# Graph attention scoring: the products of u and the absolute difference, four of 512 columns per group or two of 1024

## The chip, the cores and the metric

The kernel runs on one core of a Trainium2 chip. The metric is the time of one execution on the device in microseconds (us); several runs are made and the median is told. Beside them one further execution is profiled, and everything that is said of single instructions comes from that one. The engines are called as the profile calls them: PE (matrix products), DVE (vector), ACT (scalar), POOL (GpSimd) and SP (sync).

## What is computed

A layer of graph attention on 2500 nodes and 40000 edges with 8 heads of 64 values, followed by a mixture of experts. The change lies in the score of an edge, which for each head is

```python
diff = hr_dst - hr_src
score = s_src + s_dst + jnp.einsum('hed,hd->he', diff, a_dif) \
      + jnp.einsum('hed,hd->he', jnp.abs(diff), a_abs) \
      + jnp.einsum('hed,hd->he', hr_src * hr_dst, a_prd)
alpha = jax.nn.leaky_relu(score, negative_slope=ALPHA)
```

The scores go through a softmax over the edges of a source node, and then weigh the messages that are summed for it. The kernel needs no product of `hr_src` and `hr_dst`: it takes hr_src * hr_dst as half of (hr_src² + hr_dst² − diff²). What is left for the edge is the sum over d of |diff| · (a_abs − ½ a_prd · |diff|); the rest is linear and comes from small tables. With ab = |diff| and u = a_abs − ½ a_prd · ab, the product u · ab is what the change is about.

## The kernel before

The program has stages: projections and a sort of the edges, scoring, summing of messages, routing and experts. They follow one another, and no message is summed before all scores are there.

Scoring (`score_edges`, from line 679) works on 84 groups (`G`) of four tiles of 128 edges. Fourteen groups make a strip of scores (`STRIPS`), and there are six strips. A group n goes through these steps:

- POOL gathers the rows of the target nodes with four indirect DMAs (L765), five groups ahead at most. For group n + 5 it waits until PE has turned all of group n.
- DVE makes the one-hot matrix of the source nodes (`one_hot`, L783).
- PE fetches the source rows of tile t with three matmuls into one of three PSUM banks, and a small fourth one (`fetch`, L935 and L939). The last one tells DVE that the tile is there (`gathered`).
- DVE subtracts (`subtract`, L790), a tile of 512 columns at a time: "differences" below. Difference t frees a PSUM bank for a later fetch.
- PE turns chunk c of the group's four tiles (`turn`, L948, four transposes). It waits for the fourth difference of the group.
- ACT makes ab from the turned chunk (L1009) and u from ab (L1011): `weigh`, chunk after chunk.
- DVE multiplies u by ab in place (`times`, L794), once for each of the four chunks: "products" below.
- PE reduces the products over d with eight matmuls (`reduce`, L967). It waits once, before the first, for all four products of the group (semaphore `vr`).

Each engine takes its instructions in the order in which they are written, so the order is set by three loops over n. In turn n PE does fetch 0 of group n, turn 0 of group n − 1, fetch 1, turn 1, fetch 2, turn 2, then the reduction of group n − 2, then fetch 3 and turn 3. In turn n DVE does difference 0 of group n, product 3 of group n − 2, difference 1, the one-hot matrix of group n + 1, product 0 of group n − 1, difference 2, product 1, difference 3, a small sum (`sum_lin`, L798), product 2 and a small addition (`add_lin`, L807). At the end of some turns DVE has more: in six of them a scan (`lead_penalties`, L823 and L825, after groups 9 to 14), and after each of the first five strips four turns with one operation each (`strip_scores`: L835, the scan L838, L840, L842). In turns 2 to 8 `penalties` (L814) stands at the beginning.

Of the kernel before, what the change touches and what calls it, by code (L numbers as in the profile page):

```python
# [10 lines left out]
ALU = mybir.AluOpType  # L11
# [10 lines left out]
CH = F // P  # L22
# [5 lines left out]
G = Q // GT  # L28
# [650 lines left out]
def score_edges(nc, k, sem, a, table_d, both_d, local_d, he_d, early_d):  # L679
# [9 lines left out]
    with ExitStack() as ctx:  # L689
        s = Space(nc, ctx)  # L690
        half = 2 * CH * LC
        ab, uv = (k["rows"][:, n * half:(n + 1) * half].rearrange("p (r c j) -> p r c j", r=2, c=CH) for n in range(2))
# [29 lines left out]
        abr, ur, vr, red, extras = sem("abs_ready"), sem("u_ready"), sem("v_ready"), sem("reduced"), sem("extras_ready")  # L722
# [55 lines left out]
        def on_vector(dve):  # L778
            link = k["dve_chain"].on(dve)
            mark = k["dve_chain"].mark  # L780
            def one_hot(n):
                dve.wait_ge(locs[n % LRING], 16 * (n // LRING + 1))
                dve.tensor_scalar(hot[:, n % 2, :], spread[:, n % LRING, :], k["line"][:, :], None, ALU.is_equal).then_inc(hots, 1)  # L783

            def subtract(n, t):
                if t == 0:
                    dve.wait_ge(got[n % RING], 16 * GT * (n // RING + 1))
                dve.wait_ge(gathered, GT * n + t + 1)
                row = rows_of(n)[:, t, 0:F]
                dve.tensor_tensor(row, row, gs_ps[:, use(n, t) % 3, :], ALU.subtract).then_inc(dready, 1)  # L790

            def times(n, c):
                dve.wait_ge(ur, CH * n + c + 1)
                dve.tensor_tensor(uv[:, n % 2, c, :], uv[:, n % 2, c, :], ab[:, n % 2, c, :], ALU.mult).then_inc(vr, 1)  # L794

            def sum_lin(n):

                dve.tensor_reduce(lin_sum[:, :, :], lin_ps[:, n % 2, 0:GT * 3 * HEADS].rearrange("p (t i h) -> p t h i", t=GT, i=3),  # L798
                                  AX_X, ALU.add).then_inc(lin_summed, 1)

            def add_lin(n):

                tg, st = order[n]
                if tg >= 2 and st == 0:
                    dve.wait_ge(red, STRIPS * (tg - 1))
                dve.wait_ge(lin_summed, n + 1)
                dve.tensor_tensor(extra[:, tg % 2, :, :, st, :], lin_sum[:, :, :].rearrange("p t (c h) -> p t c h", c=CH),  # L807
                                  rows_of(n)[:, :, F:TW].rearrange("p t (c h) -> p t c h", c=CH), ALU.add).then_inc(extras, 1)

            def penalties(t):  # L810
                n = t + PICK_AT
                width = LC if t < TG else 1
                dve.wait_ge(picked, t + 1)
                dve.tensor_scalar(pen[:, t * LC:t * LC + width], gs_ps[:, (use(n, 0) - 1) % 3, 0:width], -1.0, BIG,  # L814
                                  ALU.add, ALU.mult).then_inc(dready, 1)

            def lead_penalties(tg):

                lo, hi = tg * LC, (tg + 1) * LC
                if tg == 0:  # L820
                    dve.wait_ge(dready, use(TG + PICK_AT, 0))
                    mark(dve.memset(lead[:, 0:1], 0.0))
                    link(dve.tensor_tensor_scan(lead[:, 1:hi], pen[:, 1:hi], pen[:, 1:hi], 0.0, ALU.min, ALU.min))  # L823
                else:
                    link(dve.tensor_tensor_scan(lead[:, lo:hi], pen[:, lo:hi], pen[:, lo:hi], lead[:, lo - 1:lo], ALU.min, ALU.min))  # L825
                if tg == TG - 1:
                    mark(dve.tensor_tensor(ends[:, 0:1], lead[:, L - 1:L], pen[:, 0:1], ALU.add))
                    link(dve.tensor_tensor(ends[:, 2:3], lead[:, L - 1:L], pen[:, L:L + 1], ALU.add))
# [17 lines left out]
            inside = lambda n: 0 <= n < G  # L846
            for n in range(G + 2):
                if 0 <= n - PICK_AT <= TG:
                    penalties(n - PICK_AT)
                if n < G:  # L850
                    subtract(n, 0)
                if inside(n - 2):
                    times(n - 2, 3)
                if n < G:
                    subtract(n, 1)
                if n + 1 < G:
                    one_hot(n + 1)
                if inside(n - 1):
                    times(n - 1, 0)
                if n < G:  # L860
                    subtract(n, 2)
                if inside(n - 1):
                    times(n - 1, 1)
                if n < G:
                    subtract(n, 3)
                    sum_lin(n)
                if inside(n - 1):
                    times(n - 1, 2)
                if n < G:
                    add_lin(n)  # L870
                if 0 <= n - LEAD_AT < TG:
                    lead_penalties(n - LEAD_AT)
                for step in range(4):
                    if n >= STRIPS + 4 + step and (n - 4 - step) % STRIPS == 0 and n - 4 - step < G:
                        strip_scores((n - 4 - step) // STRIPS - 1, step)
# [34 lines left out]
        def on_tensor(pe):  # L910
# [41 lines left out]
            def reduce(n):  # L952
                tg, st = order[n]
                if st == 0 and tg >= 1:
                    pe.wait_ge(kept, tg)
                column = slice(30 - 2 * st, 62 - 2 * st)
                final = st == STRIPS - 1
                if final:
                    pe.wait_ge(extras, n + 1)
                    for t in range(GT):  # L960
                        pe.matmul(sc_ps[:, t * P:(t + 1) * P],
                                  extra[:, tg % 2, t, :, :, :].rearrange("p c s h -> p (c s h)"), k["ident"][:, :],
                                  start=False, stop=False, skip_group_check=True)
                for c in range(CH):
                    if n == G - 1 or c == 0:
                        pe.wait_ge(vr, CH * n + (c + 1 if n == G - 1 else CH))
                    last = pe.matmul(sc_ps[32 * c:32 * (c + 1), :], heads[:, column], uv[:, n % 2, c, :],  # L967
                                     start=(st == 0), stop=final, tile_position=(0, 32 * c), skip_group_check=True)
                last.then_inc(red, 1)
# [32 lines left out]
        def on_scalar(act):  # L1002
# [30 lines left out]
            act.copy(att[:, 0:GT, :, :, :].rearrange("p t c s h -> p (t c s h)"), d_ps[:, (TG - 1) % 2, :]).then_inc(att_kept, 1)  # L1033

        return dict(sync=on_sync, gpsimd=on_gpsimd, scalar=on_scalar, tensor=on_tensor, vector=on_vector)


# [1013 lines left out]
```

## Time and profile before

| | |
|---|---|
| runs | 1494.44, 1491.74, 1491.33 us; median 1491.74 |
| the profiled execution | 1492.95 us, with a span of 1491.2 us from its first to its last instruction |
| busy over the span | PE 1292.0 us (87%), DVE 1092.2 (73%), POOL 754.1 (51%), ACT 733.6 (49%) |
| scoring | first fetch at 214.6 us, last at 756.9 us |
| products (L794) | 336 instructions of 128x512, mean 683 ns |
| differences (L790) | 204 and 132 instructions of 128x512, mean 681 ns |
| u and ab on ACT | 336 each, mean 814 and 582 ns |

The rows of the timeline give the start of an instruction in us from the start of the span, its length, engine and line, what it writes and reads, and how many are merged; in brackets stands the idle time of the engine before it and what ended it, where that is told. The ends of matmuls are modelled. A group that the chapter below calls plain is one at whose turn DVE has no additional operation.

### The profile page before, as it was taken

Reading aid. Unit: us, or ns where it says so; the run is one execution under the profiler, and the core shown is the slowest. Engines: PE = TensorE matmul, PEld = TensorE weight load, DVE = VectorE, ACT = ScalarE, POOL = GpSimd, SP = SyncE. Lnnn points to the kernel's source line nnn. Section 1 sums busy time; section 2 is a strip of 40 time slices with the busy share of each in tenths; the row PEclk is TensorE's granted clock in tenths of the full one; section 3 lists DMA queues with packets and bytes.
Section 4 is the critical chain, followed back from the end, with each engine's and each line's share of the span. In section 5 each row is a group of like instructions: output and inputs, shape, how many; then the busy total and the mean of one; then the engine's idle time right before and its main releaser. Section 6 shows DMA issues by size and latency. Waiting matters only on the chain. (4 is left out here: it accounts for less than half of the span.)

```text
span 1491.2 us, 23860 instructions
## 1 busy us (share of the span) xinstructions
PE 1292.0 (87%) x6804; PEld 826.3 (55%) x6805; DVE 1092.2 (73%) x2258; ACT 733.6 (49%) x1237; POOL 754.1 (51%) x858
## 2 busy tenths in 40 slices
PE   6999967999999999999967797888897856999995
PEld 2555534555555555555536576666675733777762
DVE  8998876999989898998989576676675776112116
ACT  5555415888888888888851000000000172555541
POOL 1201035767666666666536665655665501455651
PEclk9999978999999999999987898998988965999998
DMA  9233358888888888888837877767876137343478
GB/s 240 91 114 140 128 182 251 274 267 269 289 263 278 268 273 282 269 279 275 260 99 224 262 232 231 262 222 230 260 226 212 57 126 244 116 135 128 135 246 312
DMA packets 141701, 322.60 MB, mean 216 GB/s; under 512 B 30163, under 2 KB 46279, under 8 KB 141595
## 3 DMA queue, kind: packets, MB, share of 16 engines
q0 software_dynamic: 62816, 212.87, 45.6%
q1 hardware_dynamic: 74524, 103.15, 20.5%
q10 hardware_dynamic: 4256, 5.24, 1.0%
q8 instruction: 58, 0.95, 0.3%
q14 instruction: 47, 0.39, 0.1%
HBM read 255.27 MB, written 65.93 MB: 215 GB/s over the span
## 5 line engine op out<-in xcount | busy, mean ns | idle before, releaser
L1315 PE MATMUL m_ps<-msg,hot 128*128 128x260 f32 x1344 | 335.1, 407 | 59.6 <-issue 54.9
L1315 PEld LDWEIGHTS m_ps<-msg,hot 128*128 128x128 f32 x1344 | 272.3, 203 | 122.4 <-issue 78.6
L1152 POOL DMA_INDIRECT rows<-he_d,target x234 | 231.7, 990 | 137.6 <-DVE msg L1233 70.2
L935 PE MATMUL gs_ps<-room,hot_t 128*128 x1008 | 278.2, 386 | 6.0 <-DVE hot_t L783 3.7
L1011 ACT ACTIVATE rows<-rows,raw_a 128x512 f32<-128x512 f32 x336 | 273.6, 814 | 11.2
L1009 ACT ACTIVATE rows<-d_ps 128x512 f32<-128x512 f32 x336 | 195.6, 582 | 101.9 <-PE d_ps L948 49.6
L794 DVE TENSOR_TENSOR rows<-rows 128x512 f32<-128x512 f32 x336 | 229.3, 683 | 15.6 <-ACT rows L1011 8.7
L1233 DVE TENSOR_TENSOR msg<-rows,room 128x512 f32<-128x512 f32 x336 | 211.8, 683 | 0.8
L765 POOL DMA_INDIRECT x_sb<-table_d,target x150 | 149.9, 999 | 101.6 <-PE d_ps L948 70.6
L1169 ACT COPY room<-m_ps 128x520 f32<-128x520 f32 x20 | 11.8, 592 | 371.7 <-PE m_ps L1315 276.6
L790 DVE TENSOR_TENSOR x_sb<-x_sb,gs_ps 128x512 f32<-128x512 f32 x204 | 138.8, 681 | 33.4 <-PE lin_ps L939 13.3
L935 PEld LDWEIGHTS gs_ps<-room,hot_t 128*128 128x128 bf16 x1008 | 92.7, 99 | 121.1 <-issue 78.8
L948 PE MATMUL d_ps<-ident,x_sb 128*128 128x128 f32 x816 | 132.1, 285 | 23.1 <-DVE x_sb L790 20.6
L1767 DVE TENSOR_TENSOR y<-y_ps,b_sb 128x512 f32<-128x512 f32 x47 | 32.5, 691 | 158.4 <-PE y_ps L1706 158.4
L1243 DVE TENSOR_TENSOR hot<-iota,local 128x512 f32<-128x512 f32 x84 | 58.1, 691 | 114.8 <-remote 64.3
L765 POOL DMA_INDIRECT rows<-table_d,target x99 | 100.6, 1016 | 57.4 <-PE d_ps L948 36.1
L948 PEld LDWEIGHTS d_ps<-ident,x_sb 128*128 128x128 f32 x816 | 87.2, 143 | 57.5 <-DVE x_sb L790 21.8
L790 DVE TENSOR_TENSOR rows<-rows,gs_ps 128x512 f32<-128x512 f32 x132 | 89.9, 681 | 11.1 <-PE lin_ps L939 7.7
L967 PE MATMUL sc_ps<-rows,heads 128*32 128x512 f32 x672 | 91.6, 605 | 5.6 <-issue 4.4
L1695 PE MATMUL h_ps<-xt,up_w 128*128 128x128 f32 x752 | 94.6, 281 | 0.0
L948 PE MATMUL d_ps<-ident,rows 128*128 128x128 f32 x528 | 84.1, 282 | 9.5 <-DVE rows L790 6.6
L1695 PEld LDWEIGHTS h_ps<-xt,up_w 128*128 128x128 f32 x752 | 90.8, 197 | 0.5 <-issue 0.5
(342 smaller groups left out, 1779.8 us busy)
## 6 DMA issues: line engine op xcount, KB each, us to landing
rows<-early_d SPq DMA_DIRECT2D x84, 256.0 KB
early_d<-x_sb SPq DMA_DIRECT2D x51, 256.0 KB
x_sb<-local_d SPq DMA_DIRECT2D x84, 128.0 KB
early_d<-rows SPq DMA_DIRECT2D x33, 256.0 KB
table_d<-rows POOLq DMA_DIRECT2D x10, 520.0 KB, 3.3
both_d<-rows POOLq DMA_DIRECT2D x10, 520.0 KB, 4.4
he_d<-he SPq DMA_DIRECT2D x20, 256.0 KB, 2.0
both_d<-he SPq DMA_DIRECT2D x20, 256.0 KB, 2.3
```

The lines of the kernel that those rows point to most:

```text
L765: pool.indirect_dma_start(home_of(n)[:, t * TW:HOME if wide else (t + 1) * TW], None, both_d if wide else table_d, bass.IndirectOffsetOnAx ...
L790: dve.tensor_tensor(row, row, gs_ps[:, use(n, t) % 3, :], ALU.subtract).then_inc(dready, 1)
L794: dve.tensor_tensor(uv[:, n % 2, c, :], uv[:, n % 2, c, :], ab[:, n % 2, c, :], ALU.mult).then_inc(vr, 1)
L935: pe.matmul(gs_ps[:, use(n, t) % 3, :], h, hrs[:, bass.ds(blk, 1), piece, :].rearrange("p a f -> p (a f)"), start=(piece == 0), stop=(piec ...
L948: last = pe.transpose(d_ps[:, c % 2, t * P:(t + 1) * P], rows_of(n)[:, t, c * P:(c + 1) * P], k["ident"][:, :])
L967: last = pe.matmul(sc_ps[32 * c:32 * (c + 1), :], heads[:, column], uv[:, n % 2, c, :], start=(st == 0), stop=final, tile_position=(0, 32 ...
L1009: act.activation(ab[:, j, c, :], d_ps[:, c % 2, :], ACT.Abs).then_inc(abr, 1)
L1011: act.activation(uv[:, j, c, :], ab[:, j, c, :], ACT.Identity, bias=raw[:, 0, c:c + 1], scale=raw[:, 1, c:c + 1]).then_inc(ur, 1)
L1152: pool.indirect_dma_start(g[:, r, t, :, :, :].rearrange("p c h d -> p (c h d)"), None, he_d, bass.IndirectOffsetOnAxis(ap=k["target"][:, q ...
L1233: dve.tensor_tensor(msgs[:, r, t, :, :, 0:D], g[:, n % ROWS, t, :, :, :], bcast(weight, 3, D), ALU.mult).then_inc(made, 1)
L1315: last = pe.matmul(m_ps[:, bass.ds(slot[t], 1), j, 0:HEADS // 2 * HW].rearrange("p a f -> p (a f)"), hot[:, r, t, :], halves[:, r, t, j, : ...
L1695: last = pe.matmul(h_ps[:, j, h * P:(h + 1) * P], up_w[:, j, c, h * P:(h + 1) * P], xt[:, j, c, :], start=(c == 0), stop=(c == CH - 1))
```

## The change

A product covers two chunks: `times(n, c)` works on chunks c and c + 1, 1024 columns, and waits for the second u of the pair. Products 2 and 3 of group n − 2 stand where product 3 stood, products 0 and 1 of group n − 1 where product 2 stood; nothing stands between differences 1, 2 and 3 but the one-hot matrix. The semaphore of the products counts two for a group, and the wait of PE's reduction changes with it.

```diff
             def times(n, c):
-                dve.wait_ge(ur, CH * n + c + 1)
-                dve.tensor_tensor(uv[:, n % 2, c, :], uv[:, n % 2, c, :], ab[:, n % 2, c, :], ALU.mult).then_inc(vr, 1)
+
+                dve.wait_ge(ur, CH * n + c + 2)
+                dve.tensor_tensor(uv[:, n % 2, c:c + 2, :], uv[:, n % 2, c:c + 2, :], ab[:, n % 2, c:c + 2, :],
+                                  ALU.mult).then_inc(vr, 1)
...
                 if n < G:
                     subtract(n, 0)
                 if inside(n - 2):
-                    times(n - 2, 3)
+                    times(n - 2, 2)
                 if n < G:
                     subtract(n, 1)
                 if n + 1 < G:
                     one_hot(n + 1)
-                if inside(n - 1):
-                    times(n - 1, 0)
                 if n < G:
                     subtract(n, 2)
-                if inside(n - 1):
-                    times(n - 1, 1)
                 if n < G:
                     subtract(n, 3)
                     sum_lin(n)
                 if inside(n - 1):
-                    times(n - 1, 2)
+                    times(n - 1, 0)
                 if n < G:
                     add_lin(n)
...
                 for c in range(CH):
-                    if n == G - 1 or c == 0:
-                        pe.wait_ge(vr, CH * n + (c + 1 if n == G - 1 else CH))
+                    if c == 0 or n == G - 1 and c == 2:
+                        pe.wait_ge(vr, 2 * n + (c // 2 + 1 if n == G - 1 else 2))
```

How this moves the instructions on DVE is seen in one turn with a scan (L825 before, L827 now), from the end of the turn before: `src_rows` is the wait for a fetched tile, `u_ready` that for u, `dve_chain` DVE's own. Before:

```order
L825 SCALAR_TENSOR_TENSOR lead<-pen,lead 128x512
L790 TENSOR_TENSOR x_sb<-x_sb,gs_ps 128x512 [waits src_rows,rows_in2,dve_chain]
L794 TENSOR_TENSOR rows<-rows 128x512 [waits u_ready]
L790 TENSOR_TENSOR x_sb<-x_sb,gs_ps 128x512 [waits src_rows]
L783 TENSOR_SCALAR hot_t<-x_sb,line 128x512 [waits locals_in1]
L794 TENSOR_TENSOR rows<-rows 128x512 [waits u_ready]
L790 TENSOR_TENSOR x_sb<-x_sb,gs_ps 128x512 [waits src_rows]
L794 TENSOR_TENSOR rows<-rows 128x512 [waits u_ready]
L790 TENSOR_TENSOR x_sb<-x_sb,gs_ps 128x512 [waits src_rows]
L798 TENSOR_REDUCE lin_sum<-lin_ps 128x32
L794 TENSOR_TENSOR rows<-rows 128x512 [waits u_ready]
L807 TENSOR_TENSOR extra<-lin_sum,x_sb 128x16x2 [waits lin_summed]
```

And the same turn now, with the lines of the changed file (product L795, sum L800, addition L809):

```order
L827 SCALAR_TENSOR_TENSOR lead<-pen,lead 128x512
L790 TENSOR_TENSOR x_sb<-x_sb,gs_ps 128x512 [waits src_rows,rows_in2,dve_chain]
L795 TENSOR_TENSOR rows<-rows 128x1024 [waits u_ready]
L790 TENSOR_TENSOR x_sb<-x_sb,gs_ps 128x512 [waits src_rows]
L783 TENSOR_SCALAR hot_t<-x_sb,line 128x512 [waits locals_in1]
L790 TENSOR_TENSOR x_sb<-x_sb,gs_ps 128x512 [waits src_rows] x2
L800 TENSOR_REDUCE lin_sum<-lin_ps 128x32
L795 TENSOR_TENSOR rows<-rows 128x1024 [waits u_ready]
L809 TENSOR_TENSOR extra<-lin_sum,x_sb 128x16x2 [waits lin_summed]
```

The two products between differences 1, 2 and 3 are gone; from difference 3 to the end of the product behind the next difference 0 there are two products of 1024 columns where two of 512 stood.

On PE the order stays as it was. The place that waits for the products is this one, in the changed file (turn 2, reduction, fetch 3; `v_ready` is the semaphore `vr`):

```order
L946 MATMUL d_ps<-ident,rows 128x128 [waits abs_ready,diff_ready]
L946 MATMUL d_ps<-ident,rows 128x128 x3
L965 MATMUL sc_ps<-rows,heads 32x512 [waits v_ready,strip_kept]
L965 MATMUL sc_ps<-rows,heads 32x512 x3
L933 ISA [waits diff_ready,hot_ready]
L933 MATMUL gs_ps<-room,hot_t 128x512
```

Nothing moved here, but the reduction still stands ahead of fetch 3, and its wait is now fulfilled by the second wide product of its group.

## Rows read from the trace of the kernel before

**Rows 1.** Busy time of each engine in scoring: us, PE, PEld, DVE, ACT, POOL, clock, DMA

```profile
260.00:765.00 505.00, 477.23 (x3243) 263.12 (x3240) 464.43 (x911) 428.77 (x648) 312.33 (x304) 1.00 0.83 263
```

**Rows 2.** Waits in the same stretch: us in total, times, longest us

```profile
DVE x_sb L790 <- PE lin_ps L939: 12.3, 23, 1.7
...
PE d_ps L948 <- DVE x_sb L790: 10.5, 30, 1.3
```

**Rows 3.** Timeline of DVE over a turn with a scan

```profile
311.18 0.67 DVE L790 TENSOR_TENSOR x_sb<-x_sb,gs_ps 128x512 f32<-128x512 f32 x1
311.78 0.24 DVE L798 TENSOR_REDUCE lin_sum<-lin_ps 128x32 f32<-128x96 f32 x1
311.95 0.67 DVE L794 TENSOR_TENSOR rows<-rows 128x512 f32<-128x512 f32 x1
...
312.65 1.27 DVE L825 TENSOR_TENSOR_SCAN lead<-pen,lead 128x512 bf16<-128x512 bf16 x1
313.95 0.69 DVE L790 TENSOR_TENSOR rows<-rows,gs_ps 128x512 f32<-128x512 f32 x1
314.56 0.68 DVE L794 TENSOR_TENSOR rows<-rows 128x512 f32<-128x512 f32 x1
...
317.29 0.68 DVE L794 TENSOR_TENSOR rows<-rows 128x512 f32<-128x512 f32 x1
317.89 0.67 DVE L790 TENSOR_TENSOR rows<-rows,gs_ps 128x512 f32<-128x512 f32 x1
```

**Rows 4.** Timeline of PE over the same turn: turn 2, reduction, fetch 3

```profile
314.22 0.63 PE L948 MATMUL d_ps<-ident,x_sb 128*128 128x128 f32 x4
315.30 1.06 PE L967 MATMUL sc_ps<-rows,heads 128*32 128x512 f32 x8 [0.44 <-issue]
316.30 0.82 PE L935 MATMUL gs_ps<-room,hot_t 128*128 x3
316.95 0.18 PE L939 MATMUL lin_ps<-lins,hot_t 128*128 x1
```

**Rows 5.** Groups of instructions from 60 to 765 us: busy us, mean ns, idle

```profile
L794 DVE TENSOR_TENSOR rows<-rows 128x512 f32<-128x512 f32 x336 | 229.3, 683 | 15.6 <-ACT rows L1011 8.7 <-issue 6.8
...
L513 DVE TENSOR_TENSOR sq<-sq,a_all 128x1024 f32<-128x1024 f32 x10 | 12.2, 1224 | 0.4 <-DVE key_turn_in L531 0.2
...
L825 DVE TENSOR_TENSOR_SCAN lead<-pen,lead 128x512 bf16<-128x512 bf16 x5 | 6.4, 1270 | 0.0
...
L835 DVE SCALAR_TENSOR_TENSOR al<-al 128x512 f32<-128x512 f32 x5 | 3.4, 684 | 0.0
```

**Rows 6.** Timeline of DVE over a plain turn

```profile
670.93 0.69 DVE L790 TENSOR_TENSOR rows<-rows,gs_ps 128x512 f32<-128x512 f32 x1
...
673.00 0.69 DVE L794 TENSOR_TENSOR rows<-rows 128x512 f32<-128x512 f32 x1
...
677.10 0.69 DVE L790 TENSOR_TENSOR x_sb<-x_sb,gs_ps 128x512 f32<-128x512 f32 x1 [0.34 <-PE lin_ps L939]
```

**Rows 7.** Timeline of PE over that plain turn and the one before

```profile
667.78 0.18 PE L939 MATMUL lin_ps<-lins,hot_t 128*128 x1
...
670.22 0.18 PE L939 MATMUL lin_ps<-lins,hot_t 128*128 x1
...
671.67 0.66 PE L948 MATMUL d_ps<-ident,rows 128*128 128x128 f32 x4
...
673.96 0.18 PE L939 MATMUL lin_ps<-lins,hot_t 128*128 x1
...
674.55 1.07 PE L967 MATMUL sc_ps<-rows,heads 128*32 128x512 f32 x8
...
676.21 0.18 PE L939 MATMUL lin_ps<-lins,hot_t 128*128 x1
```

**Rows 8.** Timeline of DVE: fourth differences of groups 60 and 65

```profile
614.65 0.69 DVE L790 TENSOR_TENSOR x_sb<-x_sb,gs_ps 128x512 f32<-128x512 f32 x1 [0.33 <-PE lin_ps L939]
...
646.21 0.69 DVE L790 TENSOR_TENSOR x_sb<-x_sb,gs_ps 128x512 f32<-128x512 f32 x1
```

## The prediction

> **What bounds scoring now.** I first read the busy times of the scoring stretch [rows 1]. Over 505 us at full granted clock PE is busy 477, DVE 464 and ACT 429 us: two engines are above 90%, and neither fills the time. Such a stage is a ring of waits, and a shorter instruction is worth something only where it lies on the part of the ring that arrives last. So next come the waits [rows 2]: DVE's differences wait for PE's fetches and PE's turns wait for DVE's differences. Each is late for the other at some point of a turn. Then I walk through two kinds of turn in the timelines, always from the fourth difference of one group to the fourth of the next, because turn 0 of PE starts right behind it.
>
> *A turn with a scan.* From fourth difference to fourth difference it takes 317.89 − 311.18 = 6.71 us, and DVE goes from one instruction to the next all the way [rows 3]. The scan takes 313.95 − 312.65 = 1.30 of it, so DVE's own work for a plain group is 5.41. In the same turn PE waits too: after turn 2 it stands idle 0.44 us and starts the reduction at 315.30, just behind the end of the product that DVE started at 314.56 and finished at 315.24 [rows 3, 4]. Fetch 3 stands behind the reduction on PE, 1.65 us from its start to the last small matmul at 316.95, which ends at 317.13 [rows 4]. DVE takes up the fourth difference only at 317.89, because it still has products to do. The wait for the products has 0.76 us of slack today.
>
> *A plain turn.* It takes 677.10 − 670.93 = 6.17 us [rows 6], more than DVE's 5.41. The difference at 677.10 follows 0.34 idle us that end with PE's fetch [rows 6]. PE in turn started its turn 0 at 671.67, when the difference from 670.93 was done [rows 6, 7]. One thing matters for later. The small matmul of fetch 3 started at 676.21 and ends by the model at 676.39, but DVE was released only at 677.10. In the turn before, it started at 670.22 and the difference at 670.93. Counted from the small matmul of fetch 2 (667.78 and 673.96), fetch 3 comes at +2.44 and +2.25, but the difference at +3.15 and +3.14 [rows 6, 7]. The release keeps its time although fetch 3 moved by 0.19. So something other than fetch 3's own end sets it, and fetch 3 has some 0.7 us of slack in a plain turn.
>
> **The change, part by part.**
>
> *336 products become 168.* A product of 512 columns lasts 683 ns [rows 5], and DVE starts its next instruction 317.89 − 317.29 = 0.60 us after it [rows 3]. The only product of 1024 columns of the same kind lasts 1224 ns [rows 5]. With the same overlap of 0.08 it holds DVE for 1.14 us. A pair thus costs 1.14 in place of 1.20, a group 0.12 less, 84 groups 10.1 us of DVE time. Bounds for the interval of the wide product: no less than 0.60, as a half of it takes that; no more than 1.30, as the scan does. I take 1.14, the row of the same operation and size.
>
> By the Trainium skill, page "Perfetto Trace Analysis", section "Optimizing Scalar/DVE Operations", a DVE operation on SBUF carries about 60 ns of access overhead, and larger operations help "if the engine is saturated"; 168 operations fewer would be 10.1 us by that figure, an estimate from the page. The rows' overlap gives the same saving, so what is open is only whether DVE is saturated where it counts.
>
> *The products that go from between the differences.* Differences 2 and 3 can start earlier. In a plain turn difference 3 waits for PE already, so this gives nothing there. In a turn with a scan it would give time only if PE were early, and PE is what gets later, as follows.
>
> *The reduction's wait.* PE's reduction needs all products of its group, the last of which stands behind difference 0. From a fourth difference to the end of that product DVE had two narrow products; now it has two wide ones, each 1.224 − 0.683 = 0.54 longer [rows 5]. The end moves by 1.08. Queued behind this wait on PE are fetch 3, turn 3 and the next fetch; waiting for fetch 3 is DVE's own fourth difference. u is no obstacle in these rows, since each product in them starts without a gap [rows 3, 6].
>
> - Turn with a scan: products end 315.24 + 1.08 = 316.32, reduction at 316.38, fetch 3 ends at 317.13 + 1.08 = 318.21, fourth difference at 318.23 instead of 317.89 [rows 3, 4]. The ring is 7.05 us, **0.34 longer**, although DVE's work is 0.12 shorter; DVE idles in front of difference 3. Without the scan the same ring is 7.05 − 1.30 = 5.75.
> - Six scans of the leading penalties, one in each of six turns (five rows of L825 and one of L823 before them [rows 5]): 6 × 0.34 = 2.0 us.
> - After each of five strips come four turns with one operation each: three of about 684 ns [rows 5], which with the scan's hand-over of 0.03 hold DVE 0.71, and one scan. New rings: 5.75 + 0.71 = 6.46 three times, 7.05 once, and a plain one of 6.17 behind them: 32.60 us. Today those five turns take 646.21 − 614.65 = 31.56 [rows 8]. So +1.04 for each block, **5 × 1.04 = 5.2 us**.
> - Plain turns: the product at 673.00 would start 0.54 later and end at 673.00 + 0.54 + 1.22 = 674.76; the reduction would start at 674.82 instead of 674.55 [rows 6, 7], 0.27 later. Fetch 3 then ends at 676.39 + 0.27 = 676.66, before the release at 677.10. Lower bound 0, as the slack covers it; upper bound 0.27 a turn, if the release moves along with fetch 3. I take 0.04: turn 3 follows fetch 3, would end at about 677.14, just past the release, and starts POOL's next gathers. Some 38 turns are plain (84 less 6 scans, 25 in blocks, 7 with penalties, the first and last two, and those that end a strip): **1.5 us**, bounds 0 and 10.3.
> - Turns with penalties have about half a us more: 5.75 + 0.5 = 6.25 against some 6.17, nothing to count. ACT's work does not change; ACT learns of the reduction later but waits for one two groups back. DMAs are neither added nor moved; SP's and POOL's queues keep their order, and POOL waits for turns, whose delay is in the terms above.
>
> The sum: 2.0 + 5.2 + 1.5 = **8.7 us more**. Against the profiled execution of 1492.95 us (1.75 above its span) that is 1501.65. The median of the runs lies 1.2 below that execution, so the forecast for the median is 1491.7 + 8.7 = **1500.4 us**.
>
> The same page and section of the Trainium skill also says that where DVE is not saturated but causes bubbles on other engines, breaking instructions up may let work complete sooner; the change does the opposite, and the 0.44 us in front of the reduction [rows 4] are such a bubble in this trace.
>
> **The rivals.**
>
> - *Faster: DVE sets the pace, and its saving counts.* Then 84 × 0.12 = 10.1 us go: 1481.6. For it speaks that DVE has no gap in a turn with a scan [rows 3] and is 92% busy [rows 1]. Against it: plain turns wait for PE [rows 6], and where DVE is full, PE waits for the products at the same time [rows 4]. The point that decides is which of two comes last at the fourth difference. In the turn with a scan DVE would be ready for it at 317.89 − 0.12 = 317.77, and PE's fetch 3 at 318.21 by the walk above. If PE comes 0.44 us earlier than I have it, DVE decides and the turn gets shorter. Chance 0.13.
> - *No change.* The wide product costs about 0.97, so that the new ring equals the old turn of 6.71 with a scan (7.05 − 2 × 0.17); or the releases of PE that come late anyway swallow the later fetch 3 in the heavy turns too. 1491.7. For it: the slack of 0.7 in plain turns. Against: in the turn with a scan, 0.76 of slack is set against 1.08 of delay. Chance 0.13.
> - *Slower still: the release moves with fetch 3.* If the 0.7 us by which it lags are a fixed delay behind fetch 3 in plain turns, each of 38 loses 0.27 and not 0.04: 1500.4 + 38 × 0.23 = 1509.1. Against it: the release that kept its time while fetch 3 moved by 0.19 [rows 6, 7]. Chance 0.14.
>
> **How the numbers follow.** The forecast has 0.60. A measurement of this kernel can tell about 0.2%, or 3 us, from no change. The forecast and the third rival are slower by more than that: 0.74. The second is the same: 0.13. The first is faster: 0.13. The range leaves out the faster case and what goes beyond the third rival: 1488.5 to 1510.
>
> **What the changed profile would show.** Products: 168 of about 1224 ns. A turn with a scan at about 7.05 us from fourth difference to fourth difference, with idle time on DVE ahead of that difference, ended by PE, where there is none now. PE's idle time ahead of the reduction above 1 us in such turns, and the reduction starting right behind a wide product. Plain turns still near 6.17. Scoring longer by 8 to 9 us, later stages as long as before. The prediction is wrong in its main step if turns with a scan get shorter than 6.71, if the reduction is not waiting for a product there, or if plain turns lose 0.2 us or more each.

## The result and the profile after

The changed kernel takes 1500.07 us (median of 10 runs, 1499.24 to 1506.29) against 1491.25 (10 runs, 1489.76 to 1498.31): 1.006 times as long, 95% interval 1.0044 to 1.0076. 1500.4 was forecast. The profiled execution of the changed kernel took 1503.62 us with a span of 1501.9, 10.7 longer than the span before.

The page of the changed kernel, costliest groups: the wide product and the reduction. Behind the bar stand busy us, mean ns, and the idle time ahead of the group with what ended it.

```profile
L795 DVE TENSOR_TENSOR rows<-rows 128x1024 f32<-128x1024 f32 x168 | 204.5, 1218 | 2.8 <-ACT rows L1009 2.8
...
L965 PE MATMUL sc_ps<-rows,heads 128*32 128x512 f32 x672 | 90.5, 604 | 33.2 <-DVE rows L795 21.1
```

The products went from 229.3 to 204.5 us [rows 5], and DVE's busy time over the whole span fell from 1092.2 to 1082.3. PE's idle time ahead of the reduction is now 33.2 us, and most of it ends with a wide product.

Busy time in scoring of the changed kernel, the columns of [rows 1]:

```profile
260.00:773.00 513.00, 470.66 (x3248) 264.03 (x3248) 454.15 (x750) 432.68 (x649) 325.91 (x304) 1.00 0.84 259
```

PE 471 and DVE 454 us of 513, where it was 477 and 464 of 505 [rows 1]. Both engines are less busy, and the clock is granted in full in both: the time went into waits. In the same stretch the waits are (us in total, times, longest):

```profile
DVE x_sb L790 <- PE lin_ps L937: 28.9, 39, 1.3
...
PE sc_ps L965 <- DVE rows L795: 19.2, 33, 1.3
...
PE d_ps L946 <- DVE x_sb L790: 4.7, 11, 0.5
```

DVE's wait for fetches has more than doubled [rows 2]. The reduction's wait for products, 0.8 us in total before, is now 19.2. The wait of PE's turns for differences has halved.

DVE's timeline over the turn with a scan that answers to [rows 3]:

```profile
313.54 0.69 DVE L790 TENSOR_TENSOR x_sb<-x_sb,gs_ps 128x512 f32<-128x512 f32 x1 [0.40 <-PE lin_ps L937]
...
317.46 1.22 DVE L795 TENSOR_TENSOR rows<-rows 128x1024 f32<-128x1024 f32 x1
318.60 0.68 DVE L790 TENSOR_TENSOR rows<-rows,gs_ps 128x512 f32<-128x512 f32 x1
...
319.53 0.67 DVE L790 TENSOR_TENSOR rows<-rows,gs_ps 128x512 f32<-128x512 f32 x1
320.60 0.69 DVE L790 TENSOR_TENSOR rows<-rows,gs_ps 128x512 f32<-128x512 f32 x1 [0.40 <-PE lin_ps L937]
```

And PE's over the same turn, answering to [rows 4]:

```profile
316.79 0.63 PE L946 MATMUL d_ps<-ident,x_sb 128*128 128x128 f32 x4
318.73 1.06 PE L965 MATMUL sc_ps<-rows,heads 128*32 128x512 f32 x8 [1.31 <-DVE rows L795]
319.73 0.82 PE L933 MATMUL gs_ps<-room,hot_t 128*128 x3
320.39 0.18 PE L937 MATMUL lin_ps<-lins,hot_t 128*128 x1
```

The wide product ends at 317.46 + 1.22 = 318.68, the reduction starts at 318.73 after 1.31 idle us, fetch 3 is through at 320.57, and the fourth difference starts at 320.60 after 0.40 us in which DVE has nothing to do. The turn takes 320.60 − 313.54 = 7.06 us, 6.71 before [rows 3].

The starts of the 84 fourth differences, taken from DVE's timeline, cut scoring into turns of each kind (us; a plain turn here is none of the other kinds, and two turns at each strip's end are set apart):

| turns | before | after | forecast | measured |
|---|---|---|---|---|
| 6 with leading scans | 40.5 | 42.6 | +2.0 | +2.1 |
| 25 in blocks | 157.3 | 165.7 | +5.2 | +8.4 |
| 33 plain | 205.0 | 201.1 | +1.5 | −3.9 |
| 7 after groups 2 to 8 (6 of them with penalties) | 43.6 | 44.5 | 0 | +0.9 |
| 8 at the ends of strips, 2 last | 63.4 | 64.2 | 0 | +0.8 |

The row with penalties hides two changes: the six turns that have them went from 37.5 to 38.8 us, and the seventh, a plain one, from 6.13 to 5.75.

The last fourth difference comes at 765.99 us, 757.36 before: 8.6 later, of which 0.4 is there by group 2. The other 2.1 us of the span's 10.7 lie behind scoring; the profiled execution is 3.6 us above the median of its kernel's runs, so they are not put down to the change.

So the sum came out, but two of its terms did not: blocks cost 3.2 us more than forecast, and plain turns, forecast to lose 1.5, gained 3.9, a miss of 5.4. With the 1.7 us of the two rows that were put at nothing, these errors nearly cancel. That the median was met within 0.4 us is luck. The one block shown before took 646.21 − 614.65 = 31.56 us [rows 8]; now it takes 654.01 − 620.85 = 33.16, where 32.60 was forecast:

```profile
620.85 0.69 DVE L790 TENSOR_TENSOR x_sb<-x_sb,gs_ps 128x512 f32<-128x512 f32 x1 [1.18 <-PE lin_ps L937]
...
654.01 0.69 DVE L790 TENSOR_TENSOR x_sb<-x_sb,gs_ps 128x512 f32<-128x512 f32 x1 [1.20 <-PE lin_ps L937]
```

Its five turns are 6.47, 7.07, 6.59, 6.49 and 6.54, forecast as 6.46, 7.05, 6.46, 6.46 and 6.17. The last of them, a plain one, carries 0.37 of the miss of 0.56. Plain turns now come in two lengths, 19 of 5.75 and 14 of 6.51 to 6.64, often in turn. Why is to be seen where the two stand side by side. DVE's timeline of the changed kernel, third and fourth difference of a turn of 6.55 and of the next, of 5.75:

```profile
409.71 0.67 DVE L790 TENSOR_TENSOR x_sb<-x_sb,gs_ps 128x512 f32<-128x512 f32 x1
411.59 0.69 DVE L790 TENSOR_TENSOR x_sb<-x_sb,gs_ps 128x512 f32<-128x512 f32 x1 [1.21 <-PE lin_ps L937]
...
417.33 0.69 DVE L790 TENSOR_TENSOR rows<-rows,gs_ps 128x512 f32<-128x512 f32 x1 [0.40 <-PE lin_ps L937]
```

PE's timeline there, fetch 3 of the one turn and of the other:

```profile
409.91 0.82 PE L933 MATMUL gs_ps<-room,hot_t 128*128 x3
410.56 0.18 PE L937 MATMUL lin_ps<-lins,hot_t 128*128 x1
...
416.46 0.82 PE L933 MATMUL gs_ps<-room,hot_t 128*128 x3
417.12 0.18 PE L937 MATMUL lin_ps<-lins,hot_t 128*128 x1
```

In the short turn the difference starts 417.33 − 417.30 = 0.03 us behind the end of fetch 3. In the long one it starts 411.59 − 410.74 = 0.85 behind it. That is the lag which the plain turn of the kernel before showed too (676.39 to 677.10, 0.71 [rows 6, 7]). In all 14 long plain turns it is 0.77 to 0.93 us, in all 19 short ones 0.04. What makes it was open at this point, and the last group of experiments goes after it.

### The profile page after: what moved, and what is told of

Its sections match the earlier page's. It is cut to its first block and busy times, and to the rows that moved or that the text cites. A ratio compares the mean times of both kernels' runs of the same rounds, so it can differ in the third digit from the quotient of the medians.

```text
span 1501.9 us, 23692 instructions
## 1 busy us (share of the span) xinstructions
PE 1282.2 (85%) x6804; PEld 823.0 (55%) x6805; DVE 1082.3 (72%) x2090; ACT 737.8 (49%) x1237; POOL 766.2 (51%) x858
## 5 line engine op out<-in xcount | busy, mean ns | idle before, releaser
L765 POOL DMA_INDIRECT x_sb<-table_d,target x150 | 162.6, 1084 | 95.3 <-PE d_ps L946 64.2
L795 DVE TENSOR_TENSOR rows<-rows 128x1024 f32<-128x1024 f32 x168 | 204.5, 1218 | 2.8 <-ACT rows L1009 2.8
L765 POOL DMA_INDIRECT rows<-table_d,target x99 | 105.9, 1069 | 59.7 <-PE d_ps L946 38.4
L965 PE MATMUL sc_ps<-rows,heads 128*32 128x512 f32 x672 | 90.5, 604 | 33.2 <-DVE rows L795 21.1
L1704 PE MATMUL y_ps<-w_sb,hid_t 128*128 x188 | 88.3, 593 | 0.0
```

Of the source, the lines that this page charges most:

```text
L765: pool.indirect_dma_start(home_of(n)[:, t * TW:HOME if wide else (t + 1) * TW], None, both_d if wide else table_d, bass.IndirectOffsetOnAx ...
L795: dve.tensor_tensor(uv[:, n % 2, c:c + 2, :], uv[:, n % 2, c:c + 2, :], ab[:, n % 2, c:c + 2, :], ALU.mult).then_inc(vr, 1)
L1704: last = pe.matmul(y_ps[:, j, :], ht[:, j, c, :], w2[:, bass.ds(e, 1), c, :].rearrange("p a f -> p (a f)"), start=(c == 0), stop=(c == HCH ...
```

## The experiments

They ran on three chips on which the kernel before took 1505.7, 1506.3 and 1507.7 us (medians). So times are compared as ratios to the runs of the kernel before on the same chip, and turns by their length in each trace; there is no trace of the kernel before from those chips. "Scan turn" is the mean of the six turns with leading scans, "plain" that of the 33 plain ones. Before they were 6.75 and 6.21 us, in the change 7.10 and 6.09. The scan turn that the prediction walks through, 6.71 before and 7.06 now, lies below this mean, as the last of the six has two small operations more.

My theory was the ring of the prediction: both products of the last pair stand between fourth difference and reduction, fetch 3 stands behind the reduction, and the next fourth difference behind fetch 3. Rivals were that the width itself costs, that DVE's busy time counts, and that something outside this ring sets the plain turns.

### Order or width

**Narrow products in the order of the change.**

```diff
                 if inside(n - 2):
                     times(n - 2, 2)
+                    times(n - 2, 3)
...
                 if inside(n - 1):
                     times(n - 1, 0)
+                    times(n - 1, 1)
```

Beside this, `times` and the reduction's wait are as in the kernel before.

> The order of the change without its width: products 2 and 3 of group n - 2 behind difference 0, products 0 and 1 of group n - 1 behind the small sum, each of 512 columns. Ring theory: the way from fourth difference to the end of the last product is two pairs of 0.60 + 0.68 against two wide ones of 1.22, so 0.1 us longer a turn than with the change where the ring sets it: a turn with a scan 7.15 to 7.2 us, the kernel at 1501 to 1505. Width theory: no long operation is left, so about 1491.

Ratio 1.0095 [1.0069, 1.0122], scan turn 7.27, plain 6.28. One such turn on DVE, with the two pairs merged in the view:

```profile
315.55 0.69 DVE L790 TENSOR_TENSOR x_sb<-x_sb,gs_ps 128x512 f32<-128x512 f32 x1 [0.47 <-PE lin_ps L937]
...
316.32 1.28 DVE L794 TENSOR_TENSOR rows<-rows 128x512 f32<-128x512 f32 x2
...
319.58 1.28 DVE L794 TENSOR_TENSOR rows<-rows 128x512 f32<-128x512 f32 x2
...
322.80 0.69 DVE L790 TENSOR_TENSOR rows<-rows,gs_ps 128x512 f32<-128x512 f32 x1 [0.47 <-PE lin_ps L937]
```

It takes 7.25 us, a little over the 7.15 to 7.2 expected, and DVE waits for PE as in the change. Products as narrow as before lose as much as the wide ones, or more, once they stand where the change puts them. The width theory falls; the order costs.

**Wide products, the first pair moved back between differences 2 and 3.**

```diff
                 if n < G:
                     subtract(n, 2)
+                if inside(n - 1):
+                    times(n - 1, 0)
                 if n < G:
                     subtract(n, 3)
                     sum_lin(n)
-                if inside(n - 1):
-                    times(n - 1, 0)
```

> Two wide products, but the first pair of group n - 1 stands between differences 2 and 3, the second pair of group n - 2 behind difference 0 as in the change. From a fourth difference to the end of the last product there is one wide product in place of two narrow ones, 0.06 us less than before the change. Ring theory: the reduction is no later than before, a turn with a scan is DVE's own 5.29 + 1.30 = 6.6 us (6.71 before, 7.07 with the change), and the kernel is at 1486 to 1492; some of it can be lost in plain turns, where the product stands just ahead of the difference that PE waits for. Width theory: 1500 or more, as a wide operation still stands between differences.

Ratio 0.9983 [0.9967, 0.9999], scan turn 6.74, plain 6.27. One product of a group moved ahead of the fourth difference takes the loss away. The scan turn stayed 0.1 above the expectation, and DVE's timeline of this run shows where:

```profile
313.36 0.25 DVE L800 TENSOR_REDUCE lin_sum<-lin_ps 128x32 f32<-128x96 f32 x1
313.64 0.20 DVE L809 TENSOR_TENSOR extra<-lin_sum,x_sb 128x32 f32<-128x32 f32 x1
313.75 1.28 DVE L827 TENSOR_TENSOR_SCAN lead<-pen,lead 128x512 bf16<-128x512 bf16 x1
```

The addition reads the sum right ahead of it, so it starts 0.28 us after it and no longer behind a product that covered the wait.

**The same with the addition behind difference 0 of the next turn.**

```diff
+                if inside(n - 1):
+                    add_lin(n - 1)
                 if inside(n - 2):
                     times(n - 2, 2)
...
-                if n < G:
-                    add_lin(n)
```

The sum waits for the addition of the group before, as both use one tile.

> The change with the first wide product between differences 2 and 3 (as in the earlier run e4) and, beyond that, the lin addition put behind difference 0 of the following turn, so that it no longer stands directly behind the reduction that it reads. Theory ring (the turn is difference 2 to fetch 3 to difference 3 and back over the reduction; e4 still lost about 0.15 us a scan turn because the addition waited 0.28 us for the sum ahead of it): scan turns 6.55 to 6.65 us instead of e4's 6.70 to 6.74, plain turns as in e4 (6.2 to 6.3), ratio to the kernel before 0.994 to 0.997. Rival, the late arrival of PE's signals and not DVE's order sets the scan turn: scan turns 6.70 again, ratio 0.997 to 1.000.

Scan turn 6.61, as the ring has it: DVE goes without a gap from one fourth difference to the next. But the ratio is 1.0005 [0.9987, 1.0024] where 0.994 to 0.997 was expected, and plain turns are 6.33. Some 0.13 us in each of eleven turns with a scan is 1.4 us, about 0.1%, and nothing of it arrives. The expected time was missed, the expected turn was not.

**Only products 2 and 3 wide.** Products 0 and 1 stay narrow, product 0 behind the one-hot matrix, product 1 behind the sum.

```diff
+            def pair(n):
+                dve.wait_ge(ur, CH * n + 4)
+                dve.tensor_tensor(uv[:, n % 2, 2:4, :], uv[:, n % 2, 2:4, :], ab[:, n % 2, 2:4, :], ALU.mult).then_inc(vr, 2)
...
-                    times(n - 2, 3)
+                    pair(n - 2)
```

(against the kernel before)

> Only products 2 and 3 of a group become one over 1024 columns, behind difference 0; products 0 and 1 stay narrow, product 0 behind the one-hot and product 1 behind the sum of lin. Theory ring: between difference 2 of one turn and difference 2 of the next stands one narrow product (0.69) less than in the kernel before, and the last product of a group comes 0.54 us later than in the kernel before; both halves nearly cancel in turns without a scan (6.1 to 6.2 as before), scan turns 6.6 to 6.7, ratio 0.996 to 1.000. Rival, width theory (any wide product delays the group's first matmul and costs as the change does): ratio 1.004 to 1.008, scan turns 7.0.

Ratio 1.001 [0.9992, 1.0027], scan turn 6.68, plain 6.31: a wide product in itself costs nothing, and 84 products fewer are worth nothing that could be measured.

### DVE's busy time or the ring

One further DVE operation of 0.69 us a turn, which no other reads, is added to the changed kernel: once on the ring, ahead of difference 0, and once off it, behind difference 1.

```diff
                 if n < G:
+                    more(n)
                     subtract(n, 0)
```

> The changed kernel with one operation more on DVE in each of the 84 turns, ahead of difference 0 (iota added to iota, 128x512, 0.69 us, holds DVE about 0.61; its result is not used). It stands on the ring of the wide products and the reduction. Ring theory: every turn that the ring sets gets 0.6 longer (a turn with a scan 7.07 to 7.7, turns with one operation 6.5 to 7.1), and plain turns go from a mean of 6.1 to 6.4 to 6.5: about 35 us more than the changed kernel, a ratio to before of 1.03. Rival (DVE's busy time counts, wherever it is spent): 84 x 0.61 = 51 us more, 1.04, and the same in the run with the operation elsewhere.

```diff
                     subtract(n, 1)
+                if n < G:
+                    more(n)
```

> The same operation, as many times, behind difference 1, ahead of the one-hot matrix: on DVE as long, but between the end of the last wide product and the fourth difference, beside the reduction and fetch 3 on PE. Ring theory: there DVE idles 0.40 us ahead of the fourth difference in a turn with a scan, so such a turn gets only some 0.2 longer (7.07 to 7.3), turns with one operation too, and plain turns keep their mean of 6.1; 5 to 8 us more than the changed kernel, a ratio to before of 1.009 to 1.012. Rival (busy time): as the run with the operation ahead of difference 0.

On the ring the ratio is 1.0267 [1.025, 1.0284], scan turn 8.00, plain 6.49. Off it the ratio is 1.003 [1.0011, 1.0049], scan turn 7.15, plain 6.17. The same 84 operations are 84 × 0.61 = 51 us of DVE time at the distance to the next start. Off the ring they cost next to nothing: the ratio is not above the change's 1.006, and below the 1.009 to 1.012 expected. From group 2 to the last, its trace is 4.3 us longer than that of the change (522.4 against 518.1), and with the operation on the ring 37 us (555.1). So the place on the ring, and not DVE's busy time, decides what an operation costs here. In the first run, scan turns were 0.3 above the expectation. Its PE timeline shows why:

```profile
324.73 1.29 PE L970 MATMUL sc_ps<-rows,heads 128*32 128x512 f32 x8 [1.92 <-DVE rows L796]
325.95 1.46 PE L938 MATMUL gs_ps<-room,hot_t 128*128 x3
```

and the busy times of its stretches have the granted clock (the last but two of the numbers):

```profile
316.00:322.00 6.00, 4.79 (x34) 2.77 (x36) 5.53 (x9) 3.93 (x6) 2.54 (x3) 1.00 0.80 246
322.00:328.00 6.00, 4.08 (x23) 1.84 (x22) 4.63 (x8) 2.89 (x5) 1.88 (x2) 0.79 0.76 231
```

After PE had stood idle for 1.92 us, fetch 3 took 1.46 us where it took 0.82 in the change; the granted clock of the stretch is 0.79, a part of it thus at 1.2 in place of 2.4 GHz. That scan turn took 8.54 us, as the first of the six did, whose fetch 3 took 1.46 too. The two before it and the one behind it, in which fetch 3 was not slowed, took 7.67, as expected. The idle time alone does not decide: one turn earlier PE stood idle just as long, and the clock stayed at 1.00 (first row above).

```profile
317.06 1.07 PE L970 MATMUL sc_ps<-rows,heads 128*32 128x512 f32 x8 [1.91 <-DVE rows L796]
```

### The reduction behind fetch 3

If fetch 3 behind the reduction closes the ring, moving the reduction behind it opens it. Both kernels got this edit:

```diff
                         turn(n - 1, t)
-                    if t == 2 and n >= 2:
+                    if t == 3 and n >= 2:
                         reduce(n - 2)
```

> The changed kernel with one move on PE: the reduction of group n - 2 stands behind fetch 3 and turn 3 of its turn, no longer ahead of them. Ring theory (what costs is the way fourth difference, two wide products, reduction, fetch 3, fourth difference): fetch 3 no longer waits for the products, so the turn with a scan is DVE's own work, 5.29 + 1.30 = 6.6 us in place of 7.07, and the blocks behind a strip lose what they gained; the kernel is at 1488 to 1491 us, not slower than before. If plain turns were held by this ring alone too, they go to about 5.6 us and the kernel to about 1465. Width theory (an operation of 1.22 us keeps DVE from differences that PE waits for, wherever the reduction stands): as the changed kernel, 1500.

> The kernel before, four products of 512 columns in their old places, with the reduction behind fetch 3 and turn 3. Ring theory: in the old order DVE, not the reduction, sets a turn with a scan, so it stays at 6.71 us and the kernel at 1489 to 1492 us; the difference to the run with wide products and the same move is then DVE's saving in the turns where DVE sets the pace, 1 to 3 us. Width theory: 1491 as before, and 9 us faster than with wide products.

In the changed kernel scan turns fall to 6.61 and most plain ones to 5.69, as the ring has it, but the ratio is 1.0186 [1.0159, 1.0213]: single turns take 9 to 16 us. In the kernel before the ratio is 1.0061 [1.0042, 1.0079], scan turn 7.01 where 6.71 was expected. Both expectations of the time were missed. PE's timeline of the first run, at such turns:

```profile
359.14 0.81 PE L933 MATMUL gs_ps<-room,hot_t 128*128 x3
359.79 0.18 PE L937 MATMUL lin_ps<-lins,hot_t 128*128 x1
...
362.42 0.18 PE L937 MATMUL lin_ps<-lins,hot_t 128*128 x1
367.35 1.11 PE L946 MATMUL d_ps<-ident,x_sb 128*128 128x128 f32 x4 [4.75 <-issue]
```

DVE's there:

```profile
362.35 0.69 DVE L790 TENSOR_TENSOR x_sb<-x_sb,gs_ps 128x512 f32<-128x512 f32 x1 [2.19 <-remote]
366.60 0.69 DVE L790 TENSOR_TENSOR x_sb<-x_sb,gs_ps 128x512 f32<-128x512 f32 x1 [3.57 <-remote]
```

POOL's there:

```profile
362.84 0.95 POOL L765 DMA_INDIRECT rows<-table_d,target  x1 [0.30 <-issue]
364.09 0.94 POOL L765 DMA_INDIRECT rows<-both_d,target  x1 [0.30 <-issue]
366.90 0.94 POOL L765 DMA_INDIRECT rows<-table_d,target  x1 [1.86 <-remote]
```

Fetch 3 is through at 359.97 by the records, and the fourth difference, which waits for it, starts at 366.60; the third, at 362.35, follows idle time of the same kind. PE's turn 0, which waits for the fourth difference, stands idle for 4.75 us. In the same time POOL issues one gather after the other, 0.30 us apart, until 365.03. In this run 87 of its 336 gather issues took over 1.7 us, in the change 1 did, in the kernel before 2. So there is a second limit outside the ring, it acts through late releases of PE's waiters, and gathers are near. That they cause it was at this point only a suspicion.

The trace also holds the times at which semaphores rose, and they show what is late. Fetch 3, turn 3, the reduction and the next fetch 0 were through at 359.97, 360.83, 361.83 and 362.59; their signals rose at 366.58, 366.64, 366.73 and 366.79. That is 0.21 us for four signals of work that took 2.6 us. So it was not PE that ran late behind its modelled ends. Its signals were held and then came in a burst, while ACT's signal in between rose at 365.23, 0.01 us after its instruction's end.

### What holds the plain turns

**The bytes.** From group 5 on the fourth gather of a group takes as few columns as the other three (the rest of its rows keeps older values), in the change and in its variant with the reduction last.

```diff
-                    wide = t == GT - 1
+                    wide = t == GT - 1 and n < RING
```

> The changed kernel from which a part of the transfers is left out: from group 5 on the fourth gather of a group brings 520 columns of its rows and not 1032, so that the early rows of the messages are those of older groups. POOL issues as many gathers, a group moves 0.26 MB less of about 1.7. If the transfers hold the plain turns at a mean of 6.1 us (PE's signals reach DVE and ACT late while they run), plain turns get shorter, toward the ring's 5.75, and the kernel goes 8 to 15 us below the changed one. If the number of gathers that POOL issues holds them, or something else, plain turns stay at 6.1 and the kernel within 3 us of the changed one. Turns with a scan stay at 7.07 either way, as the ring has no transfer in it.

> Wide products, the reduction behind fetch 3 and turn 3, and the fourth gather narrowed as in the run before, so again with wrong early rows. With the reduction last and all transfers, turns of 5.69 us stood beside turns of 9 to 16 us in which signals of PE came late. If those long turns come from the transfers falling behind, they go, plain turns are about 5.7, turns with a scan 6.6, and the kernel is 20 to 30 us below the one before (ratio 0.98). If they come from POOL, which then issues gathers without a pause, they stay and the kernel is still 1 to 2% above the one before.

Ratios 1.0043 [1.0029, 1.0057] with plain turns of 6.15, and 1.017 [1.0145, 1.0195] with the long turns still there. Fewer bytes help neither.

**The number.** From group 5 on the third gather of a group is left out (its tile keeps older rows), in the change and in the kernel before.

```diff
-                for t in range(GT):
+                for t in range(GT) if n < RING else (0, 1, 3):
```

> The changed kernel; from group 5 on the third of the four gathers of a group is left out (its tile keeps older rows), all else stands. Theory POOL (plain turns alternate 5.75 and 6.55 us because the issue of four gathers a group, 4 times about 1.06 us and the waits around them, holds them): plain turns fall to about 5.75, a gain of 33 times 0.4 = 13 us, scan turns stay at 7.07, time 1.005 - 13/1500 = 0.995 to 0.998 of the kernel before. Rival, the ring of DVE and PE or the late signals hold the plain turns: 6.15 as in the change, ratio 1.003 to 1.007.

> The kernel before with the third of the four gathers of a group left out from group 5 on (its tile keeps older rows). Theory POOL: plain turns fall from about 6.2 to 5.5 to 5.7, 38 times 0.5 to 0.6 = 20 us, scan turns stay at 6.71, ratio 0.985 to 0.990. Rival, not POOL: ratio 0.998 to 1.001 and plain turns at 6.15.

Ratios 0.9877 [0.9844, 0.991] and 0.982 [0.9788, 0.9852]. In the change every plain turn takes between 5.74 and 5.84, mean 5.75; in the kernel before the mean is 5.86. Scan turns stay, 7.10 and 6.69. From 400 to 600 us the run with the narrowed fourth gather reads (the last number is GB/s):

```profile
400.00:600.00 200.00, 181.93 (x1244) 103.06 (x1266) 174.96 (x292) 168.16 (x253) 135.92 (x126) 1.00 0.79 230
```

and the change with three gathers:

```profile
400.00:600.00 200.00, 190.63 (x1323) 109.86 (x1348) 182.87 (x306) 177.36 (x268) 106.36 (x99) 1.00 0.81 242
```

It moves more bytes in a second than the first, at a higher share of DMA time, and yet is faster. For each group both bring almost the same: four gathers of 520 columns, 2080, or three of 520, 520 and 1032, 2072. Not the bytes but the number of gathers counts. A block of it, groups 60 to 65, in DVE's timeline:

```profile
605.81 0.69 DVE L790 TENSOR_TENSOR x_sb<-x_sb,gs_ps 128x512 f32<-128x512 f32 x1 [0.41 <-PE lin_ps L937]
...
638.03 0.69 DVE L790 TENSOR_TENSOR x_sb<-x_sb,gs_ps 128x512 f32<-128x512 f32 x1 [0.40 <-PE lin_ps L937]
```

32.22 us for 6.47, 7.07, 6.48, 6.46 and 5.75: with the lag gone (0.04 us in all 33 plain turns), each turn has the length that the ring gave it, and in both rows DVE is idle for 0.4 us ahead of the fourth difference. In the kernel before with three gathers a lag of 0.04 to 0.62 us is left in plain turns; with four it was 0.04 to 1.70, and 0.47 to 0.74 in most. And the change still costs what it cost: 1487.87 / 1479.03 is 1.006.

The times of the semaphores narrow it further. In the long turn at 411 us of the change the reduction was through at 409.97 and its signal rose at 411.50, followed by those of fetch 3 at 411.56 and of turn 3 at 411.62. In the short turn behind it the reduction's signal rose 0.04 us after the end. So it is in all plain turns of the change: 1.45 to 1.61 us in the 14 long ones, 0.04 in the short ones (one of the 19 is not recorded). Of ACT's and DVE's recorded signals in scoring of the change none came over 0.02 us after its instruction's end. So in the long turns fetch 3's signal came late right behind the reduction's, which had been held since before it.

What remains open is how a gather holds PE's signals, and why the change leaves 19 plain turns without a lag where the kernel before had it in nearly all. POOL itself is not full: it waits for PE between two groups of the change,

```profile
411.88 0.94 POOL L765 DMA_INDIRECT x_sb<-table_d,target  x1 [0.96 <-PE d_ps L946]
```

and the issue of a gather, its descriptors and its packets were not taken apart.

## Why the prediction came out

- **The step that decides was right.** Both wide products of the last pair stand between a fourth difference and the reduction, fetch 3 behind it, and the next fourth difference behind that. Predicted were 7.05 us for a scan turn, 0.44 us of DVE idle and over 1 us of PE idle; measured 7.06, 0.40 and 1.31. The narrow products in the same order, the wide ones with the first pair moved back, and the operation on and off the ring show that it is the order.
- **The wide product**: 1.14 us to the next start was taken from a row of the same size; 318.60 − 317.46 = 1.14.
- **Leading scans**: +2.0 forecast, +2.1 measured.
- **Blocks**: the term was too small, +5.2 against +8.4. Of the 3.2 missing, 5 × 0.37 = 1.9 are the fifth turn of each block, put at 6.17 as a plain turn and measured at 6.54 to 6.58. About 0.5 are the third turn (6.55 in the mean against 6.46) and 0.2 the fourth. The rest is spread, half a us of it in the blocks before, which took 31.46 in the mean and not 31.56.
- **Plain turns**: the sign was wrong, +1.5 forecast, −3.9 measured. The step that failed is "fetch 3 has some 0.7 us of slack in a plain turn" and its release "keeps its time": the release of fetch 3's waiter is no fixed point of a plain turn. It came late because PE's signals were held, the reduction's by about 1.5 us in the long turns of the change, and where they are not held the difference starts 0.04 us behind fetch 3. Which turns have it changed with the change. A turn without it runs at the ring's 5.75, the number that the prediction had for the ring and did not use for plain turns. Fifth and plain turns are the same kind: taken together, 38 turns, they went from 235.5 to 233.9 us, so the errors of blocks and plain turns are in part one kind of turn put in two rows. That they cancel in the sum is luck.
- **Penalties** were put at nothing and cost 1.3: the six turns took 6.46 us in the mean, where 6.25 was forecast and 6.24 was measured before.
- **The rivals.** That DVE sets the pace falls with the 0.40 us of idle time and with the 51 us of DVE work that cost next to nothing off the ring. No change falls with the price of the wide product, 1.14 and not 0.97, and with the scan turn, in which the difference starts 0.03 us behind fetch 3, so that no late release swallows anything. That the release moves with fetch 3 in all plain turns falls with their getting shorter; but the lag itself was real, and this rival looked at the right place.

By the Trainium skill, page "Perfetto Trace Analysis", section "Optimizing Scalar/DVE Operations", larger operations can help if the engine is saturated, and breaking instructions up may let work complete sooner if the engine is not saturated but makes bubbles on others. The bubble is there in the trace: PE's idle time ahead of the reduction grew from 0.44 to 1.31 us in a scan turn [rows 4]. That breaking up alone helps is not borne out: narrow products at the places of the wide ones had a ratio of 1.0095. The Trainium skill's 60 ns an operation, on the same page, would be 10.1 us for 168 operations, an estimate; DVE's busy time fell by 9.9.

Of the variants that do all the work none is clearly better than the kernel before: the best, wide products with the first pair between differences 2 and 3, is at 0.9983 [0.9967, 0.9999].

## What to carry to other kernels

Before merging two instructions, ask what waits for the first of them and what stands between the last release and its waiter: here the merged product released the reduction only at its end, and where it stood mattered more than the 0.06 us that it saved. Find the ring by a harmless operation of known length put on it and off it; two runs tell more than any share of busy time. Where a wait ends well after the instruction that it names, look for when the signal itself came. Such a lag can come and go, and its turns should not be costed by one sample.

## What was not expected of the hardware

- PE's signals can rise long after the records have PE's instruction through, several at once in a burst: in the 14 long plain turns of the change the waiter of fetch 3 starts 0.77 to 0.93 us late, and 6.6 us in the turn shown where the reduction stands last. With three gathers a group the lag of the change's plain turns is gone, with fewer bytes in four it stays (0.89 to 1.02 us).
- The issue of a gather on POOL takes 0.94 us or up to 1.99 us at the same shape; 1.02 in the mean in the kernel before, 1.26 with wide products and the reduction last.
- With PE idle for 1.92 us ahead of the reduction, the granted clock of the stretch of 6 us around it was 0.79, and a fetch took 1.46 in place of 0.82 us; after 1.91 us idle one turn earlier it was 1.00. In scoring of the change itself it stayed at 1.00, though PE stood idle for 1.31 us in a scan turn.
